# Graph network on one core: first layer of the edge network on two turns at once, segment sums in two PSUM banks

### What does this kernel compute?

```python
# 3125 nodes, 53125 edges sorted by dst, 256 features, 64 edge attributes
h = jnp.maximum(_layernorm(x, axis=-1), 0.0)
gate = jax.nn.sigmoid(jax.nn.silu(edge_attr_64 @ W1 + b1) @ W2 + b2)
msg = gate * h[src]
aggr = jax.ops.segment_sum(msg, dst, num_segments=3125)
upd = jax.nn.silu(jnp.concatenate([h, aggr], axis=-1) @ U1 + c1) @ U2 + c2
x = x + h + upd
h = jnp.maximum(_layernorm(x, axis=-1), 0.0)
...                       # then six steps of diffusion over the graph, between two linear layers
```

### What does the change do?

The first layer runs in every second step, on both turns of a pair, 512 columns a product; `psH` takes four banks, `psA` two. `hid` is doubled and lies in the memory of `acc`, which this stage doesn't use otherwise. The second layer of a turn comes two steps after its turn's step in place of one, and all that follows one step later too. `hid_ready` and `up_done` count pairs.

```diff
-BANKS = 4
+BANKS = 2
...
+        self.pair_slot = c // 2 % 2
+        self.pair, self.odd = (slots // 2) * k + c // 2, c % 2
...
-        hid = sb("hid", [128, 2, 2, 2, 2 * WIN], FP32)
+        hid = t.acc_all[:, 0:16, :].rearrange("p (q o m h) d -> p q o m (h d)", q=2, o=2, m=2)
...
-        psH = pb("psH", [128, 2, 2, 2 * WIN])
+        psH = pb("psH", [128, 2, 2, 4 * WIN])
...
-        DEPTH = 3
+        DEPTH = 4
...
-                    need(sp, up_done, g.n - (DEEP - 1))
+                    need(sp, up_done, g.pair - (DEEP // 2 - 1))
...
 # TensorE
-            bank_free = (1 - NW, 2 - NW, 3 - NW, 0)
+            bank_free = (-1, 0, 1, 2)
...
-                        last = nc.tensor.matmul(psG[:, j, :], hid[:, g.slot, j % 2, m, j // 2 * WIN:(j // 2 + 1) * WIN], w2[:, m, :],
+                        last = nc.tensor.matmul(psG[:, j, :], hid[:, g.pair_slot, j % 2, m, g.odd * 2 * WIN + j // 2 * WIN:g.odd * 2 * WIN + (j // 2 + 1) * WIN], w2[:, m, :],
...
-                g3 = back(3)
-                if g3 is not None:
-                    pe.wait_ge(high_ready, g3.n + 1)
-                    pe.wait_ge(low_ready, g3.n + 1)
-                    add_up(g3, (0, 1))
+                g4 = back(4)
+                if g4 is not None:
+                    pe.wait_ge(high_ready, g4.n + 1)
+                    pe.wait_ge(low_ready, g4.n + 1)
+                    add_up(g4, (0, 1))
                 g = back(0)
-                if g is not None:
+                if g is not None and g.odd:
+                    pe.wait_ge(rec_in[g.deep - 1], g.round * LOADS + LOADS)
                     pe.wait_ge(rec_in[g.deep], g.round * LOADS + LOADS)
-                    need(pe, hid_ready, g.n)
+                    need(pe, hid_ready, g.pair)
                     for m in range(2):
                         for odd in range(2):
                             last = nc.tensor.matmul(psH[:, odd, m, :], w1[odd * R:(odd + 1) * R, m * 128:(m + 1) * 128],
-                                                    rT[odd * R:(odd + 1) * R, g.deep, :], start=True, stop=True)
+                                                    rT[odd * R:(odd + 1) * R, g.deep - 1:g.deep + 1, :].rearrange("p q c -> p (q c)"),
+                                                    start=True, stop=True)
                     last.then_inc(up_done, 1)
-                g = back(1)
+                g = back(2)
                 if g is not None:
-                    pe.wait_ge(hid_ready, g.n + 1)
+                    pe.wait_ge(hid_ready, g.pair + 1)
                     pe.wait_ge(seeded, g.n * 2 + 1)
                     down(g, (0, 1)).then_inc(half_done, 1)
...
 # ScalarE
-                g = back(2)
+                g = back(3)
...
                 g = back(0)
-                if g is not None:
-                    act.wait_ge(up_done, g.n + 1)
-                    need(act, gate_done, g.n - 1)
+                if g is not None and g.odd:
+                    act.wait_ge(up_done, g.pair + 1)
+                    need(act, gate_done, g.n - 3)
                     for m in range(2):
-                        last = nc.scalar.activation(hid[:, g.slot, :, m, :], psH[:, :, m, :], ACT.Silu, bias=b1c[:, m:m + 1])
+                        last = nc.scalar.activation(hid[:, g.pair_slot, :, m, :], psH[:, :, m, :], ACT.Silu, bias=b1c[:, m:m + 1])
                     last.then_inc(hid_ready, 1)
-                g = back(1)
+                g = back(2)
...
-            pipeline(act, TURNS, DEPTH, step)
+            pipeline(act, TURNS, DEPTH, step, DEEP)
...
 # VectorE: sums of back(4) in place of back(3), msg_lo of back(3) in place of back(2),
 # hot and msg of back(2) in place of back(1)
...
-        t.acc = sb("acc", [P, NT, D], FP32)
+        t.acc_all = sb("acc", [128, NT, D], FP32)
+        t.acc = t.acc_all[0:P, :, :]
```

More of the change, by code:

```diff
@@ L645, in step @@
                             last = nc.tensor.matmul(psH[:, odd, m, :], w1[odd * R:(odd + 1) * R, m * 128:(m + 1) * 128],
-                                                    rT[odd * R:(odd + 1) * R, g.deep, :], start=True, stop=True)
+                                                    rT[odd * R:(odd + 1) * R, g.deep - 1:g.deep + 1, :].rearrange("p q c -> p (q c)"),
+                                                    start=True, stop=True)
                     last.then_inc(up_done, 1)
-                g = back(1)
+                g = back(2)
                 if g is not None:
-                    pe.wait_ge(hid_ready, g.n + 1)
+                    pe.wait_ge(hid_ready, g.pair + 1)
                     pe.wait_ge(seeded, g.n * 2 + 1)
                     down(g, (0, 1)).then_inc(half_done, 1)
-                if g3 is not None:
-                    add_up(g3, (2, 3))
+                if g4 is not None:
+                    add_up(g4, (2, 3))
                 if g is not None:
@@ L713, in step @@
             def step(back):
-                g3 = back(3)
-                if g3 is not None:
+                g4 = back(4)
+                if g4 is not None:
                     _, buckets = nc.values_load_multi_w_load_instructions(
-                        t.group_bucket_i[0:1, bass.ds(g3.n * NW, NW)], engines=[mybir.EngineType.DVE], min_val=0, max_val=NT - 1,
+                        t.group_bucket_i[0:1, bass.ds(g4.n * NW, NW)], engines=[mybir.EngineType.DVE], min_val=0, max_val=NT - 1,
                         skip_runtime_bounds_check_because="a sum of NT - 1 comparisons")
-                if g3 is not None:
-                    add(g3, (0, 1), buckets)
-                g = back(2)
+                if g4 is not None:
+                    add(g4, (0, 1), buckets)
+                g = back(3)
                 if g is not None:
@@ L725, in step @@
                                            in1=msg_hi[:, g.slot, :, 0:D], op0=ALU.mult, op1=ALU.subtract).then_inc(low_ready, 1)
-                if g3 is not None:
-                    add(g3, (2, 3), buckets)
-                g = back(1)
+                if g4 is not None:
+                    add(g4, (2, 3), buckets)
+                g = back(2)
                 if g is not None:
```

### What does the profiler show before the change?

One profiled execution on the slowest core, in us unless ns is written; L12 is line 12 of the kernel. 1 busy time (PEld: TensorE's weight loads), 2 busy tenths in 40 slices (PEclk: granted clock), 3 DMA queues, 4 the chain that ended last, 5 costly groups with the idle time before them and its releaser, 6 DMA issues.

```text
span 1764.0 us, 29977 instructions
## 1 busy us (share of the span) xinstructions
PE 1681.5 (95%) x8713; PEld 1055.3 (60%) x8713; DVE 930.0 (53%) x1853; ACT 867.3 (49%) x1707; POOL 572.7 (32%) x524
## 2 busy tenths in 40 slices
PE   2799999999999998897999999999999999999997
PEld 1577777777777776774566654444444444444554
DVE  6488888888888888454666654222222222222111
ACT  3577788787777884455566652222222222221111
POOL 2677777777777773543000012000000000000000
PEclk6799999999999998997899999999999999999999
DMA  7444444444444450001000000000000000000101
GB/s 192 107 118 119 118 119 118 118 117 118 117 118 118 116 144 7 21 24 44 10 1 1 1 1 0 1 1 1 1 0 1 1 0 1 0 1 1 29 15 31
DMA packets 74221, 90.42 MB, mean 51 GB/s; under 512 B 16479, under 2 KB 59809, under 8 KB 74127
## 3 DMA queue, kind: packets, MB, share of 16 engines
q0 software_dynamic: 22304, 58.80, 12.0%
q1 hardware_dynamic: 50965, 29.60, 6.8%
q10 hardware_dynamic: 868, 0.95, 0.2%
HBM read 79.68 MB, written 10.03 MB: 51 GB/s over the span
## 4 chain that ended last, share of the span: by engine, by line
PE 52%; ACT 0%; DVE 0%; POOL 0%; issue 0%; POOLq 0%
PE ps_term L1166 46%; PE ps_count L1176 4%; PE ps_count L1219 1%; PE ps_count L1208 0%; ACT counts L1235 0%; POOL cols_rep L1143 0%; DVE term L1346 0%; DVE val L1298 0%; ACT low_sum L1244 0%; DVE acc L1309 0%; DVE hot_part L1290 0%; DVE hot_key L1290 0%; POOL counts L1145 0%; POOL fullest L1146 0%; POOLq L753 0%
## 5 line engine op out<-in xcount | busy, mean ns | idle before, releaser
L1166 PE MATMUL ps_term<-term,counts 125*128 125x512 f16 x3750 | 884.5, 383 | 0.0
L1166 PEld LDWEIGHTS ps_term<-term,counts 125*128 125x128 fp8e4 x3750 | 367.8, 98 | 442.0 <-issue 2.2
L604 POOL DMA_INDIRECT hg<-h_nodes,src_of x440 | 479.1, 1089 | 154.5 <-issue 133.5
L629 PE MATMUL psG<-w,hid 128*128 128x256 f32 x1760 | 428.1, 386 | 0.0
L629 PEld LDWEIGHTS psG<-w,hid 128*128 128x128 f32 x1760 | 318.0, 191 | 71.8 <-ACT psG L666 33.1
L1298 DVE SCALAR_TENSOR_TENSOR val<-ps_term,inv_deg,low_sum 125x256 f32<-125x256 f32 x150 | 72.6, 484 | 506.5 <-ACT low_sum L1244 506.4
L1244 ACT ACTIVATE low_sum<-ps_term,inv_deg 125x256 f32<-125x256 f32 x150 | 70.8, 472 | 397.3 <-PE ps_term L1166 397.3
L711 DVE TENSOR_TENSOR sums<-sums,psA 125x257 f32 x440 | 184.8, 420 | 47.6 <-DVE sums L711 46.1
L1176 PE MATMUL ps_count<-hot_key,hot_part 128*128 128x125 f16 x625 | 168.8, 278 | 8.2 <-DVE hot_key L1290 6.9
L738 DVE SCALAR_TENSOR_TENSOR msg<-gate,hg 128x1024 f32<-128x1024 f32 x110 | 134.8, 1226 | 54.4 <-ACT gate L692 54.4
L678 ACT ACTIVATE msg_hi<-msg 128x1024 f16<-128x1024 f32 x110 | 116.7, 1060 | 93.2 <-DVE msg L738 92.4
(11 more groups left out here) (207 smaller groups left out, 1197.0 us busy)
## 6 DMA issues: line engine op xcount, KB each, us to landing
rT<-in_edge_attr_columns SPq DMA_DIRECT2D x440, 32.0 KB
hg<-h_nodes,src_of POOLq DMA_INDIRECT x440
x<-in_x SPq DMA_DIRECT2D x5, 560.0 KB
h_nodes<-h SPq DMA_DIRECT2D x5, 560.0 KB
y_nodes<-acc SPq DMA_DIRECT2D x12, 224.0 KB
out<-term SPq DMA_DIRECT2D x4, 560.0 KB
u<-in_L_gnn_U SPq DMA_DIRECT2D x1, 512.0 KB
out<-term SPq DMA_DIRECT2D x1, 448.0 KB
```

Of the source, the lines that this page charges most:

```text
L604: pool.indirect_dma_start(out=hg[:, n % DEEP, j % NW, :], out_offset=None, in_=h_dram[:, :], in_offset=bass.IndirectOffsetOnAxis(ap=t.src_ ...
L629: last = nc.tensor.matmul(psG[:, j, :], hid[:, g.slot, j % 2, m, j // 2 * WIN:(j // 2 + 1) * WIN], w2[:, m, :], start=False, stop=(j % 2 = ...
L1166: return nc.tensor.matmul(ps[b % SL][:, 0:2 * D], pe_at, term[n][:, k, :], start=(k == 0), stop=(k == NT - 1))
```

### What were the times without the change?

| | us |
|---|---|
| time, median of 3 runs | 1776.67 |
| profiled execution, its own time | 1765.77 |
| its span | 1764.0 |
| TensorE busy | 1681.5 (95%) |
| VectorE busy | 930.0 (53%) |
| ScalarE busy | 867.3 (49%) |
| GpSimd busy | 572.7 (32%) |

### Did it help?

New time over old: 1.0183, so slower.

The changed kernel takes 1808.67 us (median of 5 runs, 1795.96 to 1810.25) against 1776.67 us: 1.0183 times the kernel before, 95% interval 1.0149 to 1.0217, some 32 us slower.

The account below looks back on a forecast made before the run. The prediction took TensorE to bound the edge stage; a pair going from 11.2 to about 12.1 us, 55 times 0.9 or 49 us, plus 1 to 5 us in the drain, gave 1827 us, between 1796 and 1848.

Parts of the forecast that it names:

- The main cause: Edge stage, short step without first layer: with two banks for sums, TensorE waits for VectorE's additions; pair 11.2 to about 12.1 us.
- Bound by TensorE: Edge stage before the change: a turn takes 5.60 us and TensorE has hardly a gap in it.
- The terms of the sum: Edge stage: 0.9 us more a pair, 49 us over 55 pairs, plus 1 to 5 us in the drain.
- The wait of window 2 in the short step: Segment sums, step without first layer: TensorE waits an estimated 0.6 us until VectorE has added window 0.
- the double Silu: ScalarE in the edge stage: Silu for two turns at once pushes gate later; no size of its own given.
- The waits of windows 3 and 1: Segment sums: TensorE waits 0.4 us for window 3 in the short step, 0.2 us at the next step's window 1.
- The merged first layer: TensorE, first layer: 1.1 us twice becomes 1.85 us once, so two turns lose 0.3 us, 55 pairs some 16 us.
- The deeper pipeline: Drain of the edge stage: the pipeline is one step deeper, costing 1 to 5 us.
- The way to the other side: Edge stage: additions come early enough, 16 us gain stays less the deeper drain, ending at 1765 us; chance of faster 0.13.

### Why it came out slower, and where the prediction missed

**The main cause, as forecast.** The prediction said that the merged first layer makes a long and a short step of two even ones, that in the short step nothing stands between the sums of windows 1 and 2 but half of the second layer, and that with two PSUM banks for sums TensorE must wait there for VectorE's additions. It does: for 0.97 us in a pair of 11.75 us. Changes of one thing at a time show that it takes both. The kernel before with two banks alone, its steps still even, took 1.0022 times its time (0.9999 to 1.0045). The changed kernel with two windows of sums in each of the two banks, and so room for four (it leaves out the sums of one feature), took 1.0006 times (0.9983 to 1.0028), in place of 1.0183 (1.0149 to 1.0217); the same packing in the kernel before changed nothing (1.0009, 0.9985 to 1.0033). With one window a bank kept in the changed kernel, but the first layer spread over both steps, it was 1.0022 (0.9996 to 1.0048). The Trainium skill, Perfetto Trace Analysis, section Matmuls, says that independent groups of matmuls should rotate through different banks, so that one is evacuated while the next is multiplied. Two banks rotate in both kernels; the trace agrees with the rule where 1.07 us of first layer stand in each step (the addition of window 1 ends 0.20 us before window 2 is due), but in the short step rotation alone didn't hide the evacuation, and TensorE waited 0.30 and 0.41 us.

**Bound by TensorE.** The prediction said that TensorE bounds the stage before, with hardly a gap. GpSimd is a rival there: its gathers (313.7 us) and the 0.30 us after each of them (87.4 us) fill the whole 400 us from 200 to 600 us, and it waits for no other engine. The drain of the kernel before speaks against it. No gather starts after 661.9 us, and half a step without first layer still takes 2.17 us (669.35 to 671.52, and to 673.69), as from 406.35 to 408.52 with gathers running:

```profile
L604 POOL DMA_INDIRECT hg<-h_nodes,src_of x287 | 313.7, 1093 | 87.4 <-issue 87.4
...
661.92 1.28 POOL L604 DMA_INDIRECT hg<-h_nodes,src_of  x1 [0.30 <-issue]
...
669.35 0.27 PE L621 MATMUL psA<-msg_hi,hot_dst 128*128 128x257 f16 x1
...
671.52 0.27 PE L621 MATMUL psA<-msg_hi,hot_dst 128*128 128x257 f16 x1
```

And when half of the gathers were left out of the changed kernel with room for four windows, the pace stayed at 5.59 us a turn. In the kernel before itself no engine's work was taken away.

**The terms of the sum.** The forecast was 0.9 us a pair, 49 us, and the pairs cost 0.56 us, 30.4 us in all: right in kind, too large in size. Measured, the terms are 0.30 + 0.41 + 0.26 us of waits less 0.40 us saved. The mis-sized terms:
- The wait of window 2 in the short step was put at 0.6 us and is 0.30 us; this is most of the miss. The prediction gave no sum for the 0.6 us, but named the double Silu, which would push `gate` later, and so `msg` and the additions. In the changed kernel `msg` starts 0.83 us after the short step does (666.15 to 666.98), earlier than the 1.03 us of the kernel before (402.92 to 403.95), so the push didn't come: ScalarE, done with its double Silu, even idled 0.37 us for TensorE before the `gate` at 666.35 us. Window 2 is due 1.34 us after `msg` starts (668.32), as in the drain of the kernel before, and comes 1.64 us after it (668.62). The waits of windows 3 and 1 were forecast at 0.4 and 0.2 us and are 0.41 and 0.26 us.
- The merged first layer was forecast at 1.85 us and takes 1.92 us, but TensorE saves 0.4 us in a pair and not 0.3. In the kernel before the half of a step with a first layer takes 3.43 us (402.92 to 406.35) and the half without 2.17 us, so a first layer with its two changes between kinds of products costs 1.26 us. In the changed kernel that half takes 4.55 us (659.43 to 663.98), of which 0.26 us are a wait, so the merged one costs 2.12 us, 0.40 us less than twice 1.26 us.
- The deeper pipeline was put at 1 to 5 us in the drain. The drain from the last `msg` to the node stage is 7.6 us in both kernels; the cost is at the start, where the first product of the first layer waits for the attributes of two turns (61.6 against 56.4 us) and the first `msg` comes 4.7 us later (73.6 against 68.9 us).

**The way to the other side.** The prediction said that, if the additions came early enough, 16 us of gain would stay and the time be 1765 us. With room for four windows they did, and the gain still wasn't there (1.0006). Two more waits took it: TensorE's long step waited 0.43 us for the low part of `msg`; with that opened by one more step of distance, the second layer of the short step waited 0.35 us for a bias that ScalarE writes behind its double Silu, and the kernel was at 0.9983 (0.9951 to 1.0015). So the double Silu that the prediction named does push, but the bias and not the `gate` that `msg` waits for, and it costs time only once the other waits are gone. Two measured waits and the experiment that removed the first are shown; that removing the second would bring the gain is only argued and wasn't tried, and whether the gathers would hold such a kernel isn't shown either.

### What carries over to other kernels?

Merging work of two turns into one step takes it out of the other step, and what it hid there comes to light: before merging, ask for each wait in the step without it how long its slack (the time between the end of what it waits for and its own turn) is, here 0.20 us with 1.07 us of first layer in the step, and so none without it. The number of buffers needed is a matter of what stands between their use, not of their count: two banks were enough in even steps, and in uneven ones the kernel was 1.8% slower. And where three engines are each busy for 80 to 100% of a turn, as here, a saving of 0.4 us on one met the next circle at once (a circle is a chain of waits that leads from an engine through others back to it); the pace of a ring of engines is best read as a list of waits with their slack, not as the busy share of one.

### What did the runs show of the hardware?

Products of 64 rows, placed two side by side on the two halves of the rows, take the same time for a sum of columns, be it in eight records of 256 columns (1.07 us) or in four of 512 (1.06 us). Eight records of 512 columns take 1.92 us, so by an estimate from these numbers each such phase has about 0.20 us of start. The Trainium skill, Perfetto Trace Analysis, section Matmuls, says that larger matmuls are more efficient when they are possible. By that rule the trace doesn't agree here, as only having one phase fewer brought time.

A gather that GpSimd issues takes 0.95 us and 0.30 us to the next, but one that starts well inside VectorE's operation for `msg` or `msg_lo` is drawn out, and ends some 0.8 us or more after VectorE's operation. In the kernel with half of the gathers one lasts 1.73 us:

```profile
402.60 1.23 DVE L728 SCALAR_TENSOR_TENSOR msg_lo<-msg,msg_hi 128x1024 f16<-128x1024 f32 x1 [0.30 <-ACT msg_hi L682]
402.92 1.73 POOL L606 DMA_INDIRECT hg<-h_nodes,src_of  x1 [0.30 <-issue]
```

It ends at 404.65, 0.82 us after VectorE's operation (403.83). A gather that starts before the operation isn't drawn out, and the operation isn't either. In the changed kernel:

```profile
404.33 0.95 POOL L606 DMA_INDIRECT hg<-h_nodes,src_of  x1 [0.30 <-issue]
404.40 1.22 DVE L728 SCALAR_TENSOR_TENSOR msg_lo<-msg,msg_hi 128x1024 f16<-128x1024 f32 x1 [0.23 <-ACT msg_hi L682]
```

The Trainium skill, SBUF — State Buffer, section SBUF: two separate sides, says that VectorE and GpSimd share a pair of ports as an exclusive lock: an operation of VectorE with two SBUF inputs (against one of GpSimd that reads SBUF) or the operation of GpSimd, whichever starts first, has it for its whole length, and the other is blocked. By that rule the trace agrees for the gather of 1.73 us, and doesn't for the one at 404.33 us, beside which VectorE's operation took its usual 1.22 us. The drawn out gathers may be why GpSimd, before half of them were left out, showed hardly any wait but those of 0.30 us between gathers, and still wasn't the bound.
